# A fused attention and ternary feed-forward layer on eight cores: another schedule for the second tile's first stage while the weights are prepared

**Trace summary.** The page is one execution under the profiler, slowest core; times in us unless marked ns, Lnnn a source line. Parts: engine busy times, 40 slices in busy tenths (PEclk is TensorE's granted clock), DMA queues, the critical chain, the costliest instruction groups (busy, mean ns, idle before and its releaser), DMA issues.

```text
span 1103.6 us, 14768 instructions; the slowest of 8 cores (1094.9 to 1103.6 us)
## 1 busy us (share of the span) xinstructions
PE 1010.8 (92%) x4837; PEld 452.7 (41%) x4837; DVE 586.3 (53%) x921; ACT 342.5 (31%) x669; POOL 16.1 (1%) x33
## 2 busy tenths in 40 slices
PE   3787748896999999999999999999999999999997
PEld 1222213442444444544444445444444444444443
DVE  3888958863654654544346443634454344544333
ACT  4667654541001451124311342124310233013200
POOL 0000000000000000000000000000000000000000
PEclk9999769998999999999999999999999999999999
DMA  8999894872345412621345123523125300321021
GB/s 263 194 254 291 201 225 122 195 149 70 116 134 157 115 40 53 183 64 50 44 117 140 51 41 53 148 71 83 45 78 137 88 35 15 112 67 39 1 66 48
DMA packets 118893, 120.05 MB, mean 109 GB/s; under 512 B 94989, under 2 KB 95245, under 8 KB 118820
## 3 DMA queue, kind: packets, MB, share of 16 engines
q1 hardware_dynamic: 114852, 106.79, 37.4%
q0 software_dynamic: 3728, 12.25, 5.6%
q10 hardware_dynamic: 240, 0.07, 0.0%
HBM read 87.79 MB, written 17.31 MB: 95 GB/s over the span
## 4 chain that ended last, share of the span: by engine, by line
PE 74%; DVE 9%; issue 6%; DMA 6%; SPq 3%; ACT 2%; DVEq 0%; ACTq 0%; POOLq 0%
PE pjp L558 37%; PE fcb L544 29%; DVE below L1282 2%; DMA xy<-wpj 2%; PE pjp L544 1%; DMA Sfc<-tern 1%; PE xp L691 1%; PE xp L654 1%; DVE below L1288 1%; DMA Spj<-ternp 1%; PE xp L601 1%; DVE ternp L1294 1%; SPq L327 1%; DVE r2b L1233 1%; DMA r<-v 1%
## 5 line engine op out<-in xcount | busy, mean ns | idle before, releaser
L544 PE MATMUL fcb<-xnT,Sfc 128*128 128x512 bf16 x1792 | 409.2, 386 | 7.7 <-DVE r L1233 7.2
L558 PE MATMUL pjp<-Spj,r 128*128 128x512 fp8e4 x1664 | 366.7, 380 | 1.7 <-DVE r2b L1233 1.7
L544 PEld LDWEIGHTS fcb<-xnT,Sfc 128*128 128x128 bf16 x1792 | 172.2, 99 | 226.9 <-issue 36.2
L1233 DVE TENSOR_TENSOR r<-fcb,rpp 128x512 bf16<-128x512 f32 x192 | 131.4, 690 | 212.3 <-ACT rpp L909 212.3
L558 PEld LDWEIGHTS pjp<-Spj,r 128*128 128x128 bf16 x1664 | 160.8, 98 | 195.8 <-issue 7.1
L909 ACT ACTIVATE rpp<-fcb,hsc 128x512 f32<-128x512 f32 x192 | 130.4, 686 | 209.5 <-PE fcb L544 203.5
L1199 DVE TENSOR_TENSOR xy<-pjp,oscb 128x512 f32<-128x512 f32 x60 | 41.3, 689 | 129.8 <-PE pjp L558 129.6
L880 ACT ACTIVATE lv<-mv,cvecs 128x1 f32<-128x1 f32 x64 | 18.7, 293 | 290.1 <-DVE mv L1209 206.5
L544 PE MATMUL pjp<-xnT,Sfc 128*128 128x512 bf16 x176 | 44.9, 408 | 18.5 <-DVE r2b L1233 10.7
L558 PE MATMUL pjp<-Spj,r2b 128*128 128x512 fp8e4 x256 | 55.4, 379 | 0.0
L1204 DVE BATCH_NORM_STATS2 s<-xy 128x6 f32<-128x512 f32 x64 | 44.4, 694 | 9.4 <-DVE xy L1199 6.1
(11 more groups left out here) (151 smaller groups left out, 645.3 us busy)
## 6 DMA issues: line engine op xcount, KB each, us to landing
out<-xy SPq DMA_DIRECT2D x32, 512.0 KB, 2.9
xy<-x SPq DMA_DIRECT2D x31, 512.0 KB, 4.5
xs<-x SPq DMA_DIRECT2D x25, 512.0 KB, 4.4
xy<-wpj SPq DMA_DIRECT2D x17, 512.0 KB, 4.7
xy<-wfc SPq DMA_DIRECT2D x16, 512.0 KB, 5.4
stg<-wfc SPq DMA_DIRECT2D x10, 512.0 KB, 6.5
xs<-wpj SPq DMA_DIRECT2D x10, 512.0 KB, 5.4
xs<-wfc SPq DMA_DIRECT2D x6, 512.0 KB, 6.1
```

Source lines behind the costliest of these rows:

```text
L544: mm = te.matmul(bank, s_fc[:, dci * HF + hc * 128:dci * HF + hc * 128 + 128], xnT[:, dci * TT:(dci + 1) * TT], start=(dci == 0), stop=(dc ...
L558: mm = te.matmul(dst, squares(j)[:, hc * TT + s * 128: hc * TT + s * 128 + 128], spj_even[:, hc // 2, hc % 2, half * 512:half * 512 + 512] ...
L1233: ve.tensor_tensor(squares(j)[:, hc * TT:(hc + 1) * TT], bank, rpp[n % 2][:], ALU.mult).then_inc(v_r2, 1)
```

**Old kernel.**

- median of 3 runs: 1104.83 us (1103.49 to 1126.16)
- the profiled execution, its own time: 1105.26 us
- its span, slowest core (core 6): 1103.6 us
- spans of the eight cores: 1094.9 to 1103.6 us
- PE busy: 1010.8 us (92%)
- DVE, ACT busy: 586.3 us (53%), 342.5 us (31%)
- chain that ended last: PE 74%, DVE 9%, issue 6%, DMA 6%, SP's queue 3%, ACT 2%
- PE busy, 304 to 1103 us: 781.6 of 799 us

**Task.**

```python
def _bitlinear(x, w_latent):
    scale = clip(mean(abs(w_latent), axis=1, keepdims=True), 1e-05, None)
    tern = clip(round(w_latent / scale), -1.0, 1.0)
    w = w_latent + stop_gradient(tern - w_latent)
    return x @ (w * scale).T

x = x + _layernorm(attention(_layernorm(x), Wq, Wk, Wv, Wo))
z = _layernorm(x)                                   # rows of 1024
h = _bitlinear(z, w_fc) + gate * (z @ v.T @ fast_b.T @ u.T)   # 4096 hidden
r = maximum(h, 0.0)
x = x + _layernorm(_bitlinear(r * r, w_proj))
```

**Change tried.**

- Tile 1's chunks begin at step 39, not 36. 12 chunks stand in steps 39 to 47, and one in each of steps 48 to 59 (before: 16 in steps 36 to 47, 8 in steps 48 to 58). The last 8 still come after the last unit.
- The four transposes of tile 1's rows are issued behind unit 35's, not 36's.
- The ring keeps nine slots up to unit 57 (before: up to 48; six from there). `abssum` runs 8 units ahead up to unit 57, then 6 (before: 8, then 5).
- Even chunks of tile 1 are squared on ACT (relu with the row scale `thr`, then Square), odd chunks on DVE as before. `PLACE` holds the waits for the memory under `r2b`.
- In the attention part, the last step of a head's softmax (wait for the exponential, reciprocal, scaling) is taken out of `scores` on DVE and stands behind the next square, or the next output half, in program order.

```diff
-NRING9 = 49
-SLOT = [n % NSLOT if n < NRING9 else (7, 8, 0, 1, 2, 3)[(n - NRING9) % 6]
+NRING9 = 58
+SLOT = [n % NSLOT if n < NRING9 else (6, 7, 8, 0, 1, 2)[n - NRING9]
         for n in range(NUNIT)]
...
-XTURN = 36
+XTURN = 35
 SUMS = [[u for u in range(8, NUNIT)
-         if u - (8 if u < NRING9 else 5) == n] for n in range(NUNIT)]
+         if u - (8 if u < NRING9 else 6) == n] for n in range(NUNIT)]
 for c in range(24):
-    CHUNKS[36 + 3 * c // 4 if c < 16 else 48 + 3 * (c - 16) // 2].append(c)
+    CHUNKS[39 + 3 * c // 4 if c < 12 else 48 + (c - 12)].append(c)
 LATE = range(24, HCN)
+PLACE = {12: 49, 16: 50, 20: 58, 24: 63}
...
@@ tensor: fc, waits for the bank @@
-                elif n - 3 >= HCN:
-                    te.wait_ge(v_r2, n - 2 - HCN)
+                elif j == 1:
+                    if hc > 2 and hc % 2 == 1:
+                        te.wait_ge(a_rl, n - 2)
+                    elif hc > 2:
+                        te.wait_ge(v_r2, hc // 2 - 1)
+                elif n - 3 >= 2 * HCN:
+                    te.wait_ge(v_r2, n - 2 - 3 * HCN // 2)
...
@@ scalar @@
+                scale = thr if j == 0 or (j == 1 and hc % 2 == 0) else hsc2
                 sc.activation(rpp[n % 2][:], bank, AF.Relu,
-                              scale=(hsc2 if j > 0 else thr)[:, hc:hc + 1]
-                              ).then_inc(a_rl, 1)
-            def square(hc):
-                sc.wait_ge(a_rl, hc + 1)
-                sc.activation(r2[:, hc * TT:(hc + 1) * TT], rpp[hc % 2][:],
-                              AF.Square).then_inc(a_r2, 1)
+                              scale=scale[:, hc:hc + 1]).then_inc(a_rl, 1)
+            def square(j, hc):
+                if j == 1 and hc == 0:
+                    for m in range(NFU - 3, NFU):
+                        sc.wait_ge(d_tr[m % 3], 16 * (m // 3 + 1))
+                if j == 1 and hc in PLACE:
+                    sc.wait_ge(v_ab, PLACE[hc] + 1)
+                if j == 1 and hc == 28:
+                    sc.wait_ge(a_abs, NUNIT)
+                if j == 1 and hc == 30:
+                    for m in range(NUNIT - 3, NUNIT):
+                        sc.wait_ge(d_tr[m % 3], 16 * (m // 3 + 1))
+                sc.wait_ge(a_rl, HCN * j + hc + 1)
+                sc.activation(squares(j)[:, hc * TT:(hc + 1) * TT],
+                              rpp[hc % 2][:], AF.Square).then_inc(a_r2, 1)
+            def second(hc):
+                relu(1, hc)
+                if hc % 2 == 0:
+                    square(1, hc)
...
                 for hc in CHUNKS[n - 1] if n > 0 else ():
-                    relu(1, hc)
+                    second(hc)
...
@@ vector @@
+            def weights_of(h):
                 if h == 0:
...
+            def attend_end(t):
+                q, s = divmod(t - T_QUAD, QSTEPS)
+                if 0 <= q < 4 and s in STEP_S:
+                    weights_of(4 * q + STEP_S[s])
...
                 for hc in CHUNKS[n - 1] if n > 0 else ():
-                    square(1, hc)
+                    if hc % 2 == 1:
+                        square(1, hc)
...
                 if j > 1:
                     for hc in range(HCN):
                         square(j, hc)
+                        if hc % 4 == 0 and hc > 0:
+                            attend_end(fc_step(j, hc - 1))
```

More of the change, by code:

```diff
@@ L555, in proj_part @@
                         te.wait_ge(a_r2, hc + 1)
+                    elif s == 0 and half == 0 and j == 1:
+                        te.wait_ge(a_r2, HCN + HCN // 2)
+                        te.wait_ge(v_r2, HCN // 2)
                     elif s == 0 and half == 0:
-                        te.wait_ge(v_r2, HCN * (j - 1) + hc + 1)
+                        te.wait_ge(v_r2, HCN * (j - 2) + HCN // 2 + hc + 1)
                     mm = te.matmul(
@@ L573, in proj @@
                     else:
-                        te.wait_ge(v_r2, HCN)
+                        te.wait_ge(a_rl, 2 * HCN)
+                        te.wait_ge(v_r2, HCN // 2)
                     proj_part(i, 1, 0, HCN, pjb[i % 2]).then_inc(p_pj, 2)
@@ L904, in relu @@
                     sc.wait_ge(a_r2, n - 1)
-                elif n > 1:
-                    sc.wait_ge(v_r2, n - 1 - HCN)
+                elif HCN < n < 2 * HCN + 2 and hc % 2 == 0:
+                    sc.wait_ge(a_r2, n - hc // 2 if j == 1 else 3 * HCN // 2)
+                elif j == 1 and n > HCN:
+                    sc.wait_ge(v_r2, hc // 2)
+                elif n > 2 * HCN:
+                    sc.wait_ge(v_r2, n - 1 - 3 * HCN // 2)
                 sc.wait_ge(p_fc, n + 1)
                 bank = late[hc % 3] if j == 1 else fcb[n % 3][:, 0:TT]
+                scale = thr if j == 0 or (j == 1 and hc % 2 == 0) else hsc2
                 sc.activation(rpp[n % 2][:], bank, AF.Relu,
-                              scale=(hsc2 if j > 0 else thr)[:, hc:hc + 1]
-                              ).then_inc(a_rl, 1)
-            def square(hc):
-                sc.wait_ge(a_rl, hc + 1)
-                sc.activation(r2[:, hc * TT:(hc + 1) * TT], rpp[hc % 2][:],
-                              AF.Square).then_inc(a_r2, 1)
+                              scale=scale[:, hc:hc + 1]).then_inc(a_rl, 1)
[17 more added lines that the diff above has]
+                    square(1, hc)
             def abssum(n):
@@ L1108, in _ @@
                     relu(0, n - 3)
-                    square(n - 3)
+                    square(0, n - 3)
                 if n > 1 and n % GRP == 0 and n + 4 < NFU:
@@ L1226, in square @@
                 ve.wait_ge(a_rl, n + 1)
-                if j == 1 and hc in (0, LATE[0]):
-                    m = NFU if hc == 0 else NUNIT
+                if j == 1 and hc in (1, 29):
+                    m = NFU if hc == 1 else NUNIT
                     for k in range(m - 3, m):
@@ L1436, in _ @@
                         scaled(i + s, 0)
+                    if j > 1 and s == 0:
+                        attend_end(fc_step(j, HCN - 1))
                     if j > 1:
                         attend(proj_step(j, s, 0))
+                        attend_end(proj_step(j, s, 0))
                     if s < 3:
@@ L1443, in _ @@
                         attend(proj_step(j, s, 1))
+                        attend_end(proj_step(j, s, 1))
                     if s < 3:
```

**Predicted.** PE, almost gapless from 270.25 us, left nearly all gain to the preparation; terms made 15 us, plus perhaps 1 us for the head's scaling; as not all add, 14 us came off: 1091 us, range 1080 to 1103 us.

**After the run.** The kernel now needs 0.99% less time.

The kernel after takes 1094.22 us (median of 4 runs, 1094.13 to 1094.47), the kernel before 1104.83 us beside it (median of 3 runs, 1103.49 to 1105.53): ratio 0.9901, 95% interval 0.9884 to 0.9919, 10.6 us less. The range held it; the forecast of 1091 us was 3 us too low.

The account below looks back on a forecast made before the run.

Parts of the forecast that it names:

- After the last cut PE is empty for 5 us while a 5.19 us transpose lands, and the clock falls again: End of tile 1's preparation: cuts ending earlier against the same PE work close some 4 us of gap and slow clock.
- Earlier cuts, 4 us: Before chunk 0's square, where DVE idles 10.25 us: three cuts of some 2 us each go ahead, saving 4 us.
- an earlier turn, 1 us: Tile 1's row transposes on SP's queue: taking their turn earlier was counted at 1 us.
- Twelve squares off DVE, 4 us of 8.3: Twelve squares of 0.69 us leave DVE before the last unit; nothing gained where PE limits, so 4 of 8.3 us.
- loads further ahead, 2 us: Loads a few units further ahead in the preparation hide part of waits such as one of 6.26 us: 2 us.
- The head's scaling behind a square, perhaps 1 us: Attention part: moving the head's scaling frees perhaps 1 us, beyond the 15 us of the other terms.
- The other side, 1111 us: ACT's squares beside sums and fuller steps from 48 hold back cuts; last chunk 6 us later; no separate chance given.

**Why the prediction of 1091 us was nearly right, and by which part it was not.**

**The main cause.** The kernel before lost some 8 us in one place: after the last cut of weights, TensorE stood idle for 5.6 to 7.8 us (the eight cores; 5.63 us on core 2) because the first late squares of tile 1 (chunks 24 to 31, which follow the last unit) waited for the last weight transpose to land, to keep off the memory under it; then it ran at half clock, on core 2 sixteen matmuls in 6.35 us and not 3.61. The change closes that gap. Moving only that wait, from chunk 24's square to chunk 29's, takes the kernel before from 1104.83 to 1097.13 us, 7.7 of the 10.6 us; the first matmul on tile 1's squares starts 8.3 us earlier, of the 9.9 us of the whole change. But it is one of two means that replace each other: with the wait left in its old place, the three later steps and the earlier row transposes alone give 1096.76 us, where the kernel before took 1103.25 us beside them (ratio 0.9954, 0.9909 to 0.9999; the first matmul on tile 1's squares 6.4 us earlier), and all of the change with the wait put back gives 1094.68 us against 1094.22. There the last transpose lands early enough that TensorE, with three banks to fill, has at that place no gap over 0.8 us in the second case and none over 2.04 us in the first. The gain belongs to the gap, not to one edit.

**"After the last cut PE is empty for 5 us while a 5.19 us transpose lands, and the clock falls again": right, undersized.** The prediction counted 4 us for it, and only through earlier cuts. The first matmul on tile 1's squares comes 8.3 us earlier when this wait alone is moved. The mistake was in the size: the slow clock was named, but 4 us is less than the 5 us of idleness alone. The gap was 5.6 to 7.8 us long, and the slow matmuls in its wake cost 2.74 us more. That the change also moved the wait itself was overlooked.

**Earlier cuts, 4 us, and an earlier turn, 1 us: the mechanism happened, the sum did not.** The prediction put three cuts ahead of tile 1's first square, where DVE stood idle for 10.25 us, and had the row transposes issued a unit earlier. The last cut did start earlier by 10.1 us (246.1 to 236.0), tile 1's first matmul by 3.3 us (162.0 to 158.7). But the stages after them do not follow: with the wait moved alone, tile 1's last `fc` matmul starts at 255.7 us, in the full change at 254.1. The step that failed is adding the time that the cuts gain to the time that PE gains. These two terms and the 4 us for the gap make 9 us; the edits behind them, the steps and the turn, give 6.5 us alone, and with the wait already moved 1.7 us by the time (1097.13 to 1095.47) and 0.4 us by the first matmul on tile 1's squares. From tile 1's first `fc` matmul to its last, PE has 32 chunks and 16 parts of `proj`, 48 pieces of 1.73 us, or 83 us; this stretch takes 102.0 us before, 94.6 us with the wait moved, and 95.4 us after.

What the earlier start gives is lost again right behind it: in the 48 us from there, the granted clock is 0.87 to 0.91 on the eight cores after, and was 0.93 to 1.00 before (medians 0.89 and 0.955, which is some 3 us of full clock). The loss has a place, a new gap of PE of 3.1 to 5.4 us on the eight cores near 170 us, with a second spell of the low clock behind it; the kernel before has neither. The row transposes fill SP's queue as before, the next cut waits 6.04 us and ACT's sum 8.59 us for a load, and the chunks' relu and squares, which free PE's three banks, now stand three steps further back in the lists of ACT and DVE. The steps and the turn alone, with all squares on DVE and the old ring, make the gap too (3.5 to 5.8 us). No run has one of the two without the other, so which of them makes it is open. From 192 us on PE has no gap over 1 us until the 1.73 us in front of the rest of tile 0's `proj`, which stand there in both kernels, and cuts that end sooner have nothing left to close.

**Twelve squares off DVE, 4 us of 8.3; loads further ahead, 2 us: too much for the first, about right for the second.** With the squares back on DVE the kernel takes 1095.63 us, 1.4 us more than with half of them on ACT. With the old ring put back it takes 1095.9 us, 1.7 us more. Each is small, no larger than what the kernel before differs by between occasions, so it rests on the starts: tile 1's last `fc` matmul comes 1.8 and 1.2 us later. Nor does either add fully to the others: everything beside the moved wait is together worth 2.9 us (1097.13 to 1094.22, timed on different occasions), or 1.6 us by the first matmul on tile 1's squares (285.5 to 283.9).

**The head's scaling behind a square, perhaps 1 us: nothing.** From that matmul to the end it is 805.5 us before and 805.9 us after. The edit did what it says, DVE's wait for the exponential fell; the two waits, of DVE on the slowest core from 280 us on (us in total, times, longest), before and after:

```profile
DVE nmx L1336 <- ACT Pb L996: 19.1, 16, 3.3
```

```profile
DVE nmx L1370 <- ACT Pb L1027: 12.6, 10, 3.2
```

PE's wait for squares there did not fall with it: 7.2 us before, 7.7 us after, 8 times each. What those 8 waits are, no run isolated.

**The other side, 1111 us, did not come.** It was that ACT, with squares beside its sums, and the fuller steps hold the cuts back, so that the last chunk ends 6 us later. Tile 1's last `fc` matmul starts 9.9 us earlier. ACT does hold PE up once, for the 3.34 us near 173 us on the slowest core, but that is the new gap, which is there with all squares on DVE too, and PE has no such wait from 192 us on.

**The number.** That 14 us were taken off and 10.6 us came is in part luck: the gap was priced at half of its worth or less, and the earlier cuts and the squares at more than theirs.

**The clock.** In the gaps looked at, TensorE's granted clock is at its lower level (0.50 of full speed, 1.2 GHz) behind 5.63 us of idleness on core 2 before, and behind the nearly empty 10 us in front of tile 1's first matmul in both kernels; it stays at full speed (2.4 GHz) over the gaps of 1.66 and 1.71 us. Behind one of 2.04 us, on core 6 of the kernel with the steps and the turn alone, it fell again, and sixteen matmuls took 5.30 us. The Trainium skill, TensorE: Matmul & The Clock Gate, section "What's actually happening", says the same in kind: the throttled state is the default, and activity releases it. The trace agrees: matmuls that follow the 5.63 us gap run 6.35 us for sixteen, then return to full rate.

**What to carry to other kernels.**

Where memory is reused, put the wait for its old contents before the first write that really touches them, not before the first write of the group: here one number, 29 for 24, was worth some 8 us in the kernel before. Before adding up the gains of several edits, ask whether they close the same gap; if so, they do not add (7.7 and 6.5 us alone, 10.6 us with everything), and an engine that is then without gaps sets the end whatever the others gain. When a stage starts earlier, look at what it runs into next. Price an idle stretch of TensorE with the slow matmuls behind it.

**What was not expected of the hardware.**

The slow clock's price beside the gap: 2.74 us more for sixteen matmuls behind 5.63 us of idleness, and none at all behind 1.66 or 1.71 us (3.61 us for sixteen), while behind 2.04 us on one core it was 1.69 us (5.30 us for sixteen). So shortening a gap from 5.6 to 1.7 us gave 6.7 us and not 4.0. And starting tile 1 3.3 us sooner brought nearly nothing: a gap of 3.1 to 5.4 us opened near 170 us, and the clock fell a second time.
